# A graph layer on one core: x's rows by block, the router table by sevenths, odd place groups beside the last sums, blocks grouped from the back

## The chip, the cores and the metric

The kernel runs on one core of a Trainium2 chip. The metric is device time in microseconds (us). Engines are named as in the profile: PE (TensorE) with PEld (its weight load), DVE (VectorE), ACT (ScalarE), POOL (GpSimd), SP (SyncE); a q behind a name is that engine's sequencer, which issues DMAs, branches and drains.

## What is computed

The input is a graph of 6250 nodes with 256 features and, with both directions and a loop for each node, 206,250 edges (src, dst), sorted by dst. Cut to what matters, with layer norm written ln:

```python
edge_index = jnp.stack([src, dst])
xn = ln(x)
# 1. mean over neighbours and a linear layer; 2. linear attention over all nodes
neigh_sum = jax.ops.segment_sum(xn[src], dst, num_segments=6250)
h = jnp.concatenate([xn, neigh_sum / jnp.maximum(deg, 1.0)[:, None]], axis=-1)
out = relu(h @ W + b);  gnn = out / norm(out)
x = x + gnn + mix(xn)                      # k, v normed; (q @ (k^T v)) / N @ w_out + b_out
# 3. a router by graph attention, and four experts of which each node takes two
h = (ln(x) @ W_gat).reshape(M, 4, 4)       # loops are added to the edges again
e = leaky_relu((h * att_src).sum(-1)[src] + (h * att_dst).sum(-1)[dst], 0.2)
alpha = softmax of e over the edges of a dst
agg = segment_sum(h[src] * alpha, dst) + b_gat
scores = (ln(agg) * g + b).reshape(M, 4, 4).mean(1)
top_k(scores, 2), w = softmax of the two
x = x + sum over e of w_e * (gelu(ln(x) @ W1[e] + b1[e]) @ W2[e] + b2[e])
```

## The kernel before

Nodes stand in NB = 49 blocks of 128 (C = 7 blocks make one of NC = 7 sevenths); the router's edges stand in 128 place groups (NG) of J = 8 columns of 128 edges. The program is a row of phases. Each phase is a block (line 161) in which every engine has its own list of instructions; the engines meet at its end: POOL drains, all wait at a barrier, the semaphores are cleared (line 157), and all wait at a second one (line 158). In the trace these closing instructions carry the line at which the block ends. So lines 208, 839, 1018, 1277 and 1538 stand for the ends of the prep, slot, sum, node and router phases. Three more phases are kept for other inputs and are empty here.

- Prep (0 to 404 us): layer norm of x, the mix's products, tables. POOL gathers by line 373, one for each node block.
- Slots (404 to 517 us): where each node's edges begin; POOL gathers by line 883, again one for each block.
- Sums (517 to 1681 us), lines 1018 to 1260. The neighbour sums are one-hot products on PE, two node blocks at a time (NPAIR = 25 pairs). DVE makes one-hots, PE multiplies them to counts (line 1210), ACT copies these (line 1174), and one step later PE multiplies the counts with x's halves (`multiply`, 98 matmuls of line 1222 per pair); ACT (line 1183) and DVE (line 1126) add the halves, SP stores them (line 1072). Woven between are the place groups: for each, SP spreads 1024 destinations over the partitions (line 1078), DVE compares (`place`), PE counts equal ones (`prefix`, lines 1233 and 1236), ACT copies (line 1190), PE looks the place up (`lookup`, lines 1248 to 1250), and DVE turns it into a place (`rank`). POOL scatters edges to these places (line 1013), 8 scatters for each of the first 100 groups. A step of a pair takes PG = 5 groups; 25 steps take 125, and the last three come from `group_rest`, behind everything.
- Nodes (1683 to 1992 us), lines 1260 to 1480. POOL scatters the 224 columns left over (late). SP loads by block the neighbour sums and xn (lines 1323 and 1324), DVE takes the mean, PE turns and multiplies, ACT copies (line 1385), DVE adds to x's rows, which ACT's queue has loaded in seven pieces (line 1388). Then by sevenths the norms and the router product, at the end the two attention products over all blocks (line 1470 on) and one store of the router table (line 1328).
- Router (1997 to 3112 us), lines 1530 to 1810. POOL gathers table rows for 49 chunks, 16 indirect gathers each (line 1624); in the middle of a chunk it gathers the rows of the node block two chunks back (`gather_nodes`, line 1632). DVE works blocks off in PAIRS = 25 pairs of W = 2: scores from line 1742, node rows and sums (lines 1751 and 1753), gates, and the weighted expert outputs added to x (line 1799). PE computes the experts one pair ahead, ACT the gelu, SP stores.

The order of the work is written out by hand. `steps` runs a list of stages, each with a lag, over n steps: the first and the last steps written out, the middle as a loop of two. A wait stands in front of what needs it (`hold`), so each engine goes strictly through its own list.

## Time and profile before

| | us |
|---|---|
| median of 3 runs (3108.75 to 3121.67) | 3110.49 |
| the profiled execution | 3113.97 |
| its span | 3112.28 |
| prep, slots, sums (ends) | 404.3, 517.0, 1681.4 |
| nodes, router (ends) | 1992.4, 3111.6 |

All times below are those of the profiled execution, from the span's start. An engine's row gives its start, its length, and in square brackets how long the engine stood idle before it and who released it.

### The profile page before, as it was taken

Reading aid. Unit: us, or ns where it says so; the run is one execution under the profiler, and the core shown is the slowest. Engines: PE = TensorE matmul, PEld = TensorE weight load, DVE = VectorE, ACT = ScalarE, POOL = GpSimd, SP = SyncE. Lnnn points to the kernel's source line nnn. Section 1 sums busy time; section 2 is a strip of 40 time slices with the busy share of each in tenths; the row PEclk is TensorE's granted clock in tenths of the full one; section 3 lists DMA queues with packets and bytes.
Section 4 is the critical chain, followed back from the end, with each engine's and each line's share of the span. In section 5 each row is a group of like instructions: output and inputs, shape, how many; then the busy total and the mean of one; then the engine's idle time right before and its main releaser. Section 6 shows DMA issues by size and latency. Waiting matters only on the chain. (4 is left out here: it accounts for less than half of the span.)

```text
span 3112.3 us, 52887 instructions
## 1 busy us (share of the span) xinstructions
PE 2274.4 (73%) x16304; PEld 1723.6 (55%) x16304; DVE 1973.5 (63%) x4456; ACT 925.5 (30%) x1591; POOL 2054.1 (66%) x2078
## 2 busy tenths in 40 slices
PE   2778853888887887888884996286876677666774
PEld 1444442665555655555562885265665556555663
DVE  7887787998888888888882338224334433444335
ACT  1433302333333333333330113132223222332222
POOL 0134361777777777777775777577777777777773
PEclk7999956899999989989997995588888888888887
DMA  7512322111111111111114220311222212222221
GB/s 201 178 37 75 54 40 17 38 40 28 41 36 39 31 38 40 28 43 35 39 32 114 78 81 1 71 31 34 40 39 40 43 39 42 39 41 39 40 41 42
DMA packets 192816, 156.23 MB, mean 50 GB/s; under 512 B 95283, under 2 KB 166964, under 8 KB 192455
## 3 DMA queue, kind: packets, MB, share of 16 engines
q1 hardware_dynamic: 116135, 102.10, 13.0%
q0 software_dynamic: 67264, 43.20, 8.1%
q10 hardware_dynamic: 9216, 8.58, 0.9%
q8 instruction: 86, 1.41, 0.2%
q14 instruction: 115, 0.94, 0.1%
HBM read 121.73 MB, written 40.04 MB: 52 GB/s over the span
## 5 line engine op out<-in xcount | busy, mean ns | idle before, releaser
L1013 POOL DMA_INDIRECT router_src_sorted<-edge_src,edge_place x800 | 858.9, 1074 | 279.5 <-issue 259.9
L1624 POOL DMA_INDIRECT gather_rows<-router_table,gather_index x784 | 768.4, 980 | 239.8 <-issue 238.7
L1222 PE MATMUL ps_sums<-x_parts,counts 128*128 128x512 f16 x2450 | 637.9, 401 | 1.7 <-DVE sums L1126 1.7
L1655 PE MATMUL ps_hidden<-x1n_cols,w_sb 128*128 128x256 f32 (+1 forms) x1600 | 404.4, 418 | 301.3 <-ACT hidden L1691 295.4
L1655 PEld LDWEIGHTS ps_hidden<-x1n_cols,w_sb 128*128 128x128 f32 x1600 | 337.6, 216 | 364.2 <-ACT hidden L1691 304.4
L1174 ACT CAST counts<-ps_counts 128x800 f16<-128x800 f32 x400 | 329.6, 825 | 523.3 <-PE ps_counts L1210 513.0
L1222 PEld LDWEIGHTS ps_sums<-x_parts,counts 128*128 128x128 f16 x2450 | 314.5, 143 | 157.8 <-issue 39.0
L1742 DVE TENSOR_TENSOR slot_scores<-node_rows,slot_mask 128x328 f32<-128x328 f32 (+1 forms) x25 | 12.4, 494 | 587.8 <-DMA node_rows<-router_rows_sorted,router_starts 587.8
L1210 PE MATMUL ps_counts<-high_onehot,low_onehot 128*128 128x100 bf16 x3200 | 224.9, 216 | 190.8 <-DVE high_onehot L62 189.1
L1670 PE MATMUL ps_expert_out<-w_sb,hidden 128*128 128x256 f32 x1568 | 355.8, 380 | 0.0
L1670 PEld LDWEIGHTS ps_expert_out<-w_sb,hidden 128*128 128x128 f32 x1568 | 298.7, 191 | 50.5
L1210 PEld LDWEIGHTS ps_counts<-high_onehot,low_onehot 128*128 128x128 bf16 x3200 | 182.0, 102 | 235.7 <-issue 180.6
L62 DVE TENSOR_TENSOR low_onehot<-src_low,low_ids 128x1024 bf16<-128x1024 bf16 x400 | 273.8, 700 | 43.4 <-issue 28.9
L1013 POOL DMA_INDIRECT router_src_sorted<-attention x224 | 224.9, 1004 | 91.5 <-issue 70.7
L62 DVE TENSOR_TENSOR high_onehot<-src_high,low_ids 64x800 bf16<-64x800 bf16 x400 | 229.7, 574 | 6.3
L1691 ACT ACTIVATE hidden<-ps_hidden,b_cols 128x256 f32<-128x256 f32 (+1 forms) x400 | 158.7, 475 | 122.7 <-PE ps_hidden L1655 122.4
L639 PE MATMUL ps_kv<-wkv_cols,work 128*128 128x512 f32 x392 | 184.3, 614 | 0.0
L1699 ACT ACTIVATE node_rows<-slot_scores 128x328 f32<-128x328 f32 (+1 forms) x25 | 11.8, 471 | 483.0 <-DVE slot_scores L1747 483.0
L1190 ACT ACTIVATE places<-ps_places 128x441 f16<-128x441 f32 x128 | 69.2, 541 | 211.6 <-PE ps_places L1236 211.6
L362 POOL COPY x_parts<-x_parts_stage 128x512 f16<-128x512 f16 x49 | 30.2, 616 | 149.6 <-ACT x_parts_stage L579 149.6
L1236 PE MATMUL ps_places<-dst_high_onehot_s,dst_low_onehot_s 128*128 128x392 f16 (+7 forms) x1024 | 126.6, 267 | 0.0
L1236 PEld LDWEIGHTS ps_places<-dst_high_onehot_s,dst_low_onehot_s 128*128 128x128 f16 x1024 | 97.2, 100 | 51.4 <-issue 2.8
(302 smaller groups left out, 3654.8 us busy)
## 6 DMA issues: line engine op xcount, KB each, us to landing
dst_low_spread<-router_dst_low SPq DMA_DIRECT2D x128, 256.0 KB
router_src_sorted<-edge_src,edge_place POOLq DMA_INDIRECT x800
gather_rows<-router_table,gather_index POOLq DMA_INDIRECT x784, 2.4
router_rows_sorted<-gather_rows SPq DMA_DIRECT2D x49, 160.0 KB, 1.7
neighbour_sum<-sums SPq DMA_DIRECT2D x50, 128.0 KB, 3.0
xn_table<-x_rows SPq DMA_DIRECT2D x7, 896.0 KB
x_rows<-x_padded ACTq DMA_DIRECT2D x7, 896.0 KB, 13.6
neigh_rows<-neighbour_sum SPq DMA_DIRECT2D x49, 128.0 KB, 2.1
```

Of the source, the lines that this page charges most:

```text
L62: return nc.vector.tensor_tensor(out.rearrange("p n (w t) -> p n w t", t=2), ids.unsqueeze(2).to_broadcast([p, n, w // 2, 2]), iota.rearra ...
L639: mm = nc.tensor.matmul(pkv[:, q, half * INNER:(half + 1) * INNER], xc_[:, q, k * P:(k + 1) * P], wkv[:, k, half * INNER:(half + 1) * INNE ...
L1013: nc.gpsimd.indirect_dma_start(SL, bass.IndirectOffsetOnAxis(ap=at_, axis=0), what, None, bounds_check=CHUNKS * ROWS - 1, oob_is_err=False ...
L1174: nc.scalar.copy(at[:, q, g * G:(g + 1) * G, :].rearrange("p (k a) b -> p k (a b)", k=2), pb[:, g % 2, :, 0:G * HB]).then_inc(s["cnt_ok"], 1)
L1190: nc.scalar.activation(cp[:, q, :], pc[:, 0:(J + 1) * NB], ACT.Copy, scale=PLACE).then_inc(r["cp"], 1)
L1210: mm = nc.tensor.matmul(pb[:, g % 2, i // (G // 2), w:w + 2 * HB], ohl[:, u, c, :], ohh[:, u, c, :], start=True, stop=True)
L1222: mm = nc.tensor.matmul(pm[:, j, :], at[:, q, :, j * HB + k], xhl[:, k, :], start=k == 0, stop=k == NB - 1)
L1236: mm = nc.tensor.matmul(pc[:, (j + 1) * NB:(J + 1) * NB].rearrange("p (a b) -> p a b", b=NB), dlo[:, q, j, :], dhi[:, q, j:j + 1, 0:NB].to ...
L1624: nc.gpsimd.indirect_dma_start(row_buf[:, q, j, :], None, TAB, bass.IndirectOffsetOnAxis(ap=ix[:, c, j:j + 1], axis=0)).then_inc(got[q], 16)
L1655: mm = nc.tensor.matmul(phid[:, g % 4, (t % 2) * W * P:(t % 2) * W * P + n], w1s[:, k, t // FT, (t % FT) * P:(t % FT + 1) * P], XT[:, k, m ...
L1670: mm = nc.tensor.matmul(y_, hid[:, m % 2, e * FT + t, i * P:(i + 1) * P], w2s[:, e * FT + t, :], start=False, stop=t == FT - 1, skip_group ...
L1691: nc.scalar.activation(hid[:, m % 2, t, 0:n], phid[:, t // 2 % 4, (t % 2) * W * P:(t % 2) * W * P + n], ACT.Gelu, bias=b1c[:, t:t + 1]).th ...
```

## The change

1. Sum phase. A stage may carry a third element, and then also runs in the steps behind the last one. The place groups carry it, `group_rest` is gone, and groups 125 to 127 run in the extra step that holds the last pair's sums; `after_last` leaves out what lies past group 127.
2. Phase ends. Blocks are opened with `no_gpsimd_drain=True`, and the second barrier is asked for with semaphores only. In the program POOL has 9 drains instead of 25, the other engines 9 instead of 17 each; the one of line 157 stays, behind the first barrier.
3. Node phase. A third load of each block on SP brings x's rows, and the seven loads on ACT's queue and the wait for them go. The attention products run by sevenths, and the table is stored in seven pieces.
4. Router phase. The first pair holds block 0 alone, all others two; the last is (47, 48), where before block 48 was alone.

```diff
     def fixed(s):
-        for lag, body in stages:
-            if 0 <= s - lag < n:
+        for lag, body, *more in stages:
+            if 0 <= s - lag < n or (more and s >= n):
                 body(s - lag, (s - lag) % 2, (s - lag) // 2)
...
             nc.clear_and_free_semaphores(list(live))
-            nc.all_engine_barrier()
+            nc.all_engine_barrier(sem_only=True)
             live.clear()
         st.callback(done)
-        return st.enter_context(nc.Block())
+
+        return st.enter_context(nc.Block(no_gpsimd_drain=True))
...
-                        if after(b, 1) or c >= 0:
+                        if (after(b, 1) or c >= 0) and not after_last(b, c):
                             work(b * PG + c, (q + c) % 2, m * PG + (q * PG + c) // 2)
...
+            def after_last(b, c):
+
+                return isinstance(b, int) and b * PG + c >= NG
...
-                steps(sp, [*((0, group_steps([(0, spread)], i)) for i in range(PG)), (1, store)], NPAIR)
-                group_rest([(0, spread)])
+                steps(sp, [*((0, group_steps([(0, spread)], i), True) for i in range(PG)), (1, store)], NPAIR)
...
                     sp.dma_start(xg[:, q, :], XN[bass.ds(b * P, P), :]).then_inc(nin[q], 16)
+                    sp.dma_start(row(X, b), XP[bass.ds(b * P, P), :]).then_inc(nin[q], 16)
 
                 steps(sp, [(0, load)], NB)
-                sp.wait_ge(s["att"], 4)
-                sp.dma_start(by_block(TAB), T[:, :, :]).then_inc(s["tab_out"], 16)
-                sp.wait_ge(s["tab_out"], 16)
+                for c in range(NC):
+                    sp.wait_ge(s["att"], 4 * c + 2)
+                    sp.dma_start(by_block(TAB[c * C * P:(c + 1) * C * P, :]), T[:, c * C:(c + 1) * C, :]).then_inc(s["tab_out"], 16)
+                sp.wait_ge(s["tab_out"], 16 * NC)
...
-                for c in range(NC):
-                    act.dma_start(X[:, c * C:(c + 1) * C, :], by_block(XP[c * C * P:(c + 1) * C * P, :])).then_inc(s["x_in"], 16)
...
-                    hold(dve, nin[q], m * 32 + 32)
+                    hold(dve, nin[q], m * 48 + 48)
...
-                    if not after(b, 1):
-                        dve.wait_ge(s["x_in"], 16 * NC)
...
+        SHORT = PAIRS * W - NB
+        first = lambda m: max(0, m * W - SHORT)
+        width = lambda m: first(m + 1) - first(m)
...
-                    m, i = b // W, b % W
+                    m = (b + SHORT) // W
+                    i = b - first(m)
```

The third element is added likewise to the stages of DVE, ACT and PE, `m * W` becomes `first(m)` wherever the router phase names a pair's blocks, and the two attention products, with their chains, move into the loop over sevenths.

How the instructions move is seen in their order, here without times. SP at the end of the sum phase, before (`neighbour_sum` are the stores of the last pair's sums, `dst_low_spread` the spreads of groups 125 to 127; the register rows close the loop):

```order
L1072 DMA neighbour_sum<-sums 128x256
L35 REGISTER_ALU
L1072 ISA
L1072 DMA neighbour_sum<-sums 128x256
L81 REGISTER_ALU
L81 COMPARE_AND_BRANCH
L1072 DMA neighbour_sum<-sums 128x256 x2
L1078 DMA dst_low_spread<-router_dst_low 128x1024 x3
L1018 UNCONDITIONAL_BRANCH
```

The same place of SP after the change (lines stand two further down there):

```order
L1074 DMA neighbour_sum<-sums 128x256
L35 REGISTER_ALU
L1074 ISA
L1074 DMA neighbour_sum<-sums 128x256
L82 REGISTER_ALU
L82 COMPARE_AND_BRANCH
L1080 DMA dst_low_spread<-router_dst_low 128x1024 x3
L1074 DMA neighbour_sum<-sums 128x256 x2
L1020 UNCONDITIONAL_BRANCH
```

The three spreads have moved ahead of the two stores. PE around group 125, before: `ps_lookup` belongs to the lookup of group 124 above and of group 125 below, `ps_places` to the place products of 125; the 98 sum matmuls all stand ahead of these rows.

```order
L1250 MATMUL ps_lookup<-dst_high_onehot_s,same_low 128x49
L1233 MATMUL ps_places<-places,ident_four 128x441
L1236 MATMUL ps_places<-dst_high_onehot_s,dst_low_onehot_s 128x392
L1236 MATMUL ps_places<-dst_high_onehot_s,dst_low_onehot_s 128x343
L1236 MATMUL ps_places<-dst_high_onehot_s,dst_low_onehot_s 128x294
L1236 MATMUL ps_places<-dst_high_onehot_s,dst_low_onehot_s 128x245
L1236 MATMUL ps_places<-dst_high_onehot_s,dst_low_onehot_s 128x196
L1236 MATMUL ps_places<-dst_high_onehot_s,dst_low_onehot_s 128x147
L1236 MATMUL ps_places<-dst_high_onehot_s,dst_low_onehot_s 128x98
L1236 MATMUL ps_places<-dst_high_onehot_s,dst_low_onehot_s 128x49
L1248 MATMUL ps_lookup<-place_base,dst_low_onehot_cols 128x49
```

PE after the change, around the place products of group 126 (`ps_sums` are the sum matmuls of the last pair):

```order
L1221 MATMUL ps_sums<-x_parts,counts 128x512 x12
L1232 MATMUL ps_places<-places,ident_four 128x441
L1235 MATMUL ps_places<-dst_high_onehot_s,dst_low_onehot_s 128x392
L1235 MATMUL ps_places<-dst_high_onehot_s,dst_low_onehot_s 128x343
L1235 MATMUL ps_places<-dst_high_onehot_s,dst_low_onehot_s 128x294
L1235 MATMUL ps_places<-dst_high_onehot_s,dst_low_onehot_s 128x245
L1235 MATMUL ps_places<-dst_high_onehot_s,dst_low_onehot_s 128x196
L1235 MATMUL ps_places<-dst_high_onehot_s,dst_low_onehot_s 128x147
L1235 MATMUL ps_places<-dst_high_onehot_s,dst_low_onehot_s 128x98
L1235 MATMUL ps_places<-dst_high_onehot_s,dst_low_onehot_s 128x49
L1221 MATMUL ps_sums<-x_parts,counts 128x512 x7
```

The 98 sums are cut into pieces of 12, 12, 6, 12, 7, 12, 6 and 31, and lookups and place products stand between them. SP at the end of its node loop, before:

```order
L1323 ISA
L1323 DMA neigh_rows<-neighbour_sum 128x256
L1324 ISA
L1324 DMA xn_again<-xn_table 128x256
L81 REGISTER_ALU
L81 COMPARE_AND_BRANCH
L1328 DMA router_table<-router_rows 128x49x20
```

And after:

```order
L1321 ISA
L1321 DMA neigh_rows<-neighbour_sum 128x256
L1322 ISA
L1322 DMA xn_again<-xn_table 128x256
L1323 ISA
L1323 DMA x_rows<-x_padded 128x256
L82 REGISTER_ALU
L82 COMPARE_AND_BRANCH
L1328 DMA router_table<-router_rows 128x7x20 x7
```

A third transfer per block stands in SP's loop, and seven table stores stand where there was one.

## Rows read from the trace of the kernel before

**Rows 1.** The page's chain that ended last, shares of the span by line.

```profile
POOL gather_rows L1624 25%; POOL node_rows L1632 1%; DVE x_rows L1799 0%; DVE node_sums L1753 0%; DMA node_rows<-router_rows_sorted,router_starts 0%; DVE node_rows L1751 0%; DMA gather_index<-router_src_sorted 0%; DVE node_max L1746 0%; DVE slot_scores L1742 0%; DVE slot_scores L1744 0%; DVE slot_scores L1743 0%; DVE slot_scores L1747 0%; ACT node_rows L1699 0%; ACT router_stats L1701 0%; DVE node_sums L1755 0%
```

**Rows 2.** By source line: ns min/median/max, first and last start; phase ends.

```profile
L208 POOLq DRAIN  x1: 4723/4723/4723, 383.3 to 383.3; - x1
...
L839 POOLq DRAIN  x1: 6046/6046/6046, 485.6 to 485.6; - x1
...
L1018 POOLq EVENT_SEMAPHORE  x2: 17/17/17, 1681.2 to 1681.3; - x2
...
L1018 POOLq DRAIN  x1: 785/785/785, 1667.8 to 1667.8; - x1
...
L1277 POOLq COMPARE_BRANCH  x1: 38/38/38, 1982.9 to 1982.9; - x1
L1277 POOLq DRAIN  x1: 9123/9123/9123, 1983.0 to 1983.0; - x1
...
L1277 SPq COMPARE_BRANCH  x1: 38/38/38, 1981.8 to 1981.8; - x1
...
L1538 POOLq DRAIN  x1: 7947/7947/7947, 3070.2 to 3070.2; - x1
...
L157 POOLq DRAIN  x8: 71/96/177, 404.3 to 3111.6; - x8
```

**Rows 3.** POOL's scatters: timeline, and groups by line from 1834.2 to 1981.

```profile
1652.63 0.97 POOL L1013 DMA_INDIRECT router_src_sorted<-edge_src,edge_place  x1 [2.96 <-issue]
...
1662.87 0.97 POOL L1013 DMA_INDIRECT router_src_sorted<-edge_src,edge_place  x1 [0.31 <-issue]
...
L1013 POOL DMA_INDIRECT router_src_sorted<-attention x111 | 112.4, 1013 | 36.5 <-issue 36.5
```

**Rows 4.** Timeline, end of the sum phase.

```profile
1639.41 21.34 PE L1222 MATMUL ps_sums<-x_parts,counts 128*128 128x512 f16 x98 [1.71 <-DVE sums L1126]
...
1660.79 0.39 ACT L1183 ACTIVATE sum_high<-ps_sums 128x256 f32<-128x256 f32 x1 [10.19 <-PE ps_sums L1222]
...
1662.05 7.82 SPq L1078 DMA_DIRECT2D dst_low_spread<-router_dst_low  x3
...
1666.94 0.69 DVE L62 TENSOR_TENSOR dst_low_onehot_s<-edge_dst_low,low_ids 128x1024 f16<-128x1024 bf16 x1 [5.31 <-DMA dst_low_spread<-router_dst_low]
```

**Rows 5.** Windows: one group's place products, one lookup (length, busy, clock).

```profile
1629.33:1630.49 1.16, 1.16 (x10) 1.00 0.02 0
1631.97:1632.98 1.01, 0.98 (x26) 1.00 0.04 8
```

**Rows 6.** The page's DMA issues: count, KB each, median us to landing.

```profile
neighbour_sum<-sums SPq DMA_DIRECT2D x50, 128.0 KB, 3.0
...
neigh_rows<-neighbour_sum SPq DMA_DIRECT2D x49, 128.0 KB, 2.1
```

**Rows 7.** Node phase: DMA issues 1683 to 1720, source line 1385, window (GB/s last).

```profile
neigh_rows<-neighbour_sum SPq DMA_DIRECT2D x4, 128.0 KB, 5.6
...
L1385 ACT COPY node_cols<-ps_turn x49: 586/586/587, 1716.1 to 1870.8; 128x512 f32<-128x512 f32 x49
...
1690.00:1710.00 20.00, 0.00 (x0) 0.00 (x0) 0.56 (x2) 0.00 (x0) 15.38 (x16) 0.50 1.22 302
```

**Rows 8.** Timeline, end of the router phase.

```profile
3054.87 0.95 POOL L1632 DMA_INDIRECT node_rows<-router_rows_sorted,router_starts  x1 [0.30 <-issue]
...
3069.90 0.95 POOL L1632 DMA_INDIRECT node_rows<-router_rows_sorted,router_starts  x1 [4.08 <-DMA router_rows_sorted<-gather_rows]
...
3074.20 0.50 DVE L1742 TENSOR_TENSOR slot_scores<-node_rows,slot_mask 128x328 f32<-128x328 f32 x1 [17.84 <-DMA node_rows<-router_rows_sorted,router_starts]
...
3089.18 4.12 DVE L1799 SCALAR_TENSOR_TENSOR x_rows<-ps_expert_out,gates,x_rows 128x256 f32<-128x256 f32 x8
...
3094.00 0.33 DVE L1742 TENSOR_TENSOR slot_scores<-node_rows,slot_mask 128x164 f32<-128x164 f32 x1
...
3105.25 2.05 DVE L1799 SCALAR_TENSOR_TENSOR x_rows<-ps_expert_out,gates,x_rows 128x256 f32<-128x256 f32 x4
```

More of the change, by code:

```diff
@@ L66, in steps @@
 def steps(eng, stages, n):
-    most = max(lag for lag, _ in stages)
+    most = max(lag for lag, *_ in stages)
     def fixed(s):
-        for lag, body in stages:
-            if 0 <= s - lag < n:
+        for lag, body, *more in stages:
+            if 0 <= s - lag < n or (more and s >= n):
                 body(s - lag, (s - lag) % 2, (s - lag) // 2)
@@ L82, in steps @@
         for u in range(2):
-            for lag, body in stages:
+            for lag, body, *_ in stages:
                 c = first + u - lag
@@ L1052, in body @@
                         c = i - lag
-                        if after(b, 1) or c >= 0:
+                        if (after(b, 1) or c >= 0) and not after_last(b, c):
                             work(b * PG + c, (q + c) % 2, m * PG + (q * PG + c) // 2)
                 return body
-            def group_rest(stages):
-                for t in range(NPAIR * PG, NG + max(lag for lag, _ in stages)):
-                    for lag, work in stages:
-                        if t - lag < NG:
-                            work(t - lag, (t - lag) % 2, (t - lag) // 2)
+            assert NPAIR % 2 == 1 and NPAIR * PG <= NG and NG + 1 <= (NPAIR + 1) * PG
+            def after_last(b, c):
+                return isinstance(b, int) and b * PG + c >= NG
             @block.sync
@@ L1157, in _ @@
                     if i < PG and g >= (3 * i + 3) // 2:
-                        stages.append((0, group_steps(work, i)))
+                        stages.append((0, group_steps(work, i), True))
                         i += 1
@@ L1161, in _ @@
                 steps(dve, [*stages, (1, sums)], NPAIR)
-                group_rest(work)
                 dve.wait_ge(r["po"], NG)
@@ L1468, in _ @@
                         nc.vector.tensor_copy(T[:, d * C:(d + 1) * C, 0:GW], ph[:, d % 2, 0:C * GW].rearrange("p (b g) -> p b g", b=C)).then_inc(s["h_ok"], 1)
[L1469 to L1473 removed]
+                        dve.wait_ge(s["h_ok"], d + 1)
+                        link = chain(dve, s["att"], d, 4)
+                        some = slice(d * C, (d + 1) * C)
+                        for k, to in ((0, T[:, some, GW:PAY]), (1, AD[:, some, :])):
+                            link(TT(ta[:, some, :], T[:, some, 0:GW], att[:, k, :].unsqueeze(1).to_broadcast([P, C, GW]), ALU.mult))
+                            link(nc.vector.tensor_reduce(to, ta[:, some, :].rearrange("p b (h e) -> p b h e", e=NE), AX, ALU.add))
         def shift_of_max(st):
@@ L1655, in hidden @@
                                 mm = nc.tensor.matmul(phid[:, g % 4, (t % 2) * W * P:(t % 2) * W * P + n], w1s[:, k, t // FT, (t % FT) * P:(t % FT + 1) * P],
-                                                      XT[:, k, m * W * P:m * W * P + n], start=k == 0, stop=k == KD - 1)
+                                                      XT[:, k, first(m) * P:first(m) * P + n], start=k == 0, stop=k == KD - 1)
                         mm.then_inc(h_ps, 1)
@@ L1661, in outputs @@
                     for i in range(width(m)):
-                        b = m * W + i
+                        b = first(m) + i
                         if b >= 2:
@@ L1729, in _ @@
                     w, q = width(m), m % 2
-                    blk = slice(m * W, m * W + w)
+                    blk = slice(first(m), first(m) + w)
                     rows = nodes[:, q, 0:w, :].rearrange("p b (k c) -> p b k c", c=PAY)
@@ L1795, in _ @@
                     for i in range(w):
-                        b = m * W + i
+                        b = first(m) + i
                         dve.wait_ge(y_ps, b + 1)
```

18 lines of the change are left out of this document (5 added, 13 removed).

## The prediction

> **What bounds the kernel now.** I read the page first: the chain of waits [rows 1] is the reader's first stop. A quarter of the span is POOL issuing gathers in the router phase (lines 1538 on), which the change leaves in number and order up to one regrouping, so the bulk of the time stays; the change touches phase ends. So I read next, phase by phase, what the last engine does before the closing barrier, in the answers by source line and in timelines. There are four places to see.
>
> The sum phase ends at 1681.2 [rows 2]. Its last pair's sums run on TensorE from 1639.4 without a break, and only behind them SP issues the last three spreads at 1662.05; VectorE waits 5.31 us for the first of them and then works through three place groups alone [rows 4]. POOL's scatters had all landed by the start of its drain at 1667.8 [rows 2].
>
> The node phase ends on POOL. Its wait for the last scatter's landing ends at 1982.9, then one DRAIN takes 9.12 us, until 1992.15; SP's last wait, for the table store, had ended at 1981.8, 1.1 us earlier than POOL's [rows 2].
>
> The router phase ends on VectorE: pair 23 (blocks 46, 47) starts at 3074.20, when block 47's rows have landed, and block 48 alone comes behind it [rows 8].
>
> The drains themselves: each is as long as the indirect transfers issued since POOL last cleared its ring are many. In the scatter loops POOL stands still once for 2.96 us, against 0.31 elsewhere; the node phase's stop leaves 111 of its 224 scatters behind it, so a stop comes each 113, and that is where the count starts anew [rows 3]. The sum phase has seven such stops, of which the last stands in the rows, at 1652.63; from it to the last scatter at 1662.87, at 0.97 + 0.31 each, are nine. The drain of 1277 comes behind 111 (9.12 us), that of 1018 behind nine (0.785) [rows 2]: 0.082 and 0.087 for one transfer. Behind 49 (lines 373 and 883, one for each node block) that makes 4.1; the drains of 208 and 839 took 4.72 and 6.05 [rows 2], and I put the rest, 0.6 and 1.9, to the operation ahead still running.
>
> **The change part by part.** The sum is made against the profiled execution, 3113.97 us (span 3112.28 and 1.7 around it), which is 3.5 us above the median of 3110.49.
>
> A. Odd place groups beside the last sums. Nothing is added or removed: the three spreads are issued before the two stores, and groups 125 to 127 are woven into the 98 sum matmuls. New end on TensorE: 21.34 for the sums [rows 4], 3 x 1.16 for the place products and 4 x 1.01 for the lookups [rows 5] make 28.9 from 1639.41. One wait is added: spread 125 goes out at about 1640.1, behind the store of the pair before, and lands 4.9 us later, as the one at 1662.05 did by 1666.94 [rows 4]; with 0.69 and some 0.4 for two one-hots it is ready at 1646.1, where TensorE gets with 24 sums and a lookup by 1645.6. Half a microsecond, so 1668.8. Queued behind that wait are the remaining sums, which is why it counts. Then one half of the sums on ACT (0.39 [rows 4]) and the other on VectorE (as long, an estimate from ACT's), 0.1 of hand-over, a store that lands after 3.0 [rows 6], and about 0.3 to the barrier: 1673.0 against 1681.2, -8.1 us. Bounds: POOL's landing at 1667.8 plus its 0.8 drain is a floor, so no better than -12; if the sums wait some 1.4 us for each of the three groups, about the length of a place product and its copy, -4.
>
> B. Blocks grouped from the back. The work is the same; the single block now goes first, and pair 23 (45, 46) needs block 46, gathered at 3054.87, not 47, gathered at 3069.90 [rows 8]. From that issue to VectorE's start is 4.3 us (3069.90 to 3074.20), so pair 23 starts at 3059.2 if the pair before is done, which the 17.84 us of waiting ahead of 3074.20 says. A pair takes 19.1 us (3074.20 to 3089.18 + 4.12), and 0.7 us passes from there to the next pair's first score (3093.30 to 3094.00): 3079.0. The last block's gather, issued next after 3069.90, has landed by then. A two-block chain of 19.1 ends at 3098.1, where before the single one ended at 3105.25 + 2.05 = 3107.30 [rows 8]: -9.2, and I take -9.5, since the first pair being narrow spares POOL a little contention early. What is late next is VectorE itself. TensorE must deliver block 48's output by 3096 and can start it once block 46 is mixed at 3078. Bounds -8 and -10.5.
>
> C. Barriers without drains on four engines, at eight phase ends: -0.5 (bounds -1.2 and +0.5), of the size of the short drains of POOL at line 157 [rows 2] where nothing is to clear.
>
> D. POOL's drain at block ends goes. It is exposed only in the node phase: at 208 and 839 POOL is done early, at 1018 by 12 us, and at 1538 it ends at 3078.1, 33 us ahead of the phase's end [rows 2]. Falling away it gives -9.1. But then the 98 transfers of the first two phases stay in the ring. By 113 a stop, the sum phase's stops move and remain seven, and the node phase gets two, not one: +2.7. Net -6.4 (bounds -9.1 and 0).
>
> E. Node phase. x's rows come per block on SP, 49 transfers of 128 KB instead of seven of 896 KB on ACT, the attention products by sevenths (24 more small VectorE operations) and the table in seven stores. The first turn starts at 1716.1 [rows 7] and would come earlier, and the last store would be a seventh of the size. None of it shows: 224 scatters and their landing hold the phase until 1982.9. Nothing, as long as SP's path stays under POOL's; below I price that. The Trainium skill, "DMA: Bandwidth & Descriptors", section "Issuing engines are not separate DMA queues", says that transfers share the same 16 engines whichever engine issues them. By it moving x from ACT's queue to SP's gains no bandwidth, which would leave E at nothing too; that rows 7 show 5.6 us to landing while the seven loads run beside the block loads agrees.
>
> Sum: -8.1 - 9.5 - 0.5 - 6.4 = -24.5, which is 3089.5 against the profiled execution and 3086 against the median.
>
> **The rivals.** 1. The drain moves instead of going. One drain stays on POOL, that of line 157 where the semaphores are cleared, and it comes behind the phase's first barrier. Today it finds an empty ring and takes 71 to 177 ns [rows 2]. If the ring's clearing falls to whichever drain comes first, it takes the same 9.1 us in the node phase, and what was hidden becomes exposed: 4.1 after prep, 4.1 after line 839's block, 0.8 after the sums, and at the end of the program what remains of 7.95 less the last gather still running: 2.6 to 6.0, I take 6. D is then +15.0 in place of -6.4, total -3.1: 3107 against the median. For it: the length goes strictly by the count, so clearing is real work, and nothing clears in between (4 us of waiting between the last scatter at 1662.87 and line 1018's drain at 1667.8 did not shorten it: nine entries cost 0.785). Against it: the ring is also cleared with no drain at all, in the 2.7 us stops of the scatter loops, so a drain is not the only thing that can. The Trainium skill, "Perfetto Trace Analysis", section "Sequencer-only Instruction (DRAIN, etc)", says that such an instruction's span begins when its semaphores are satisfied and covers its execution alone. By that the 9.12 us are the drain's own work and not a wait, which speaks for this rival; the trace agrees so far, the drain begins 0.1 us after the wait ended [rows 2].
>
> 2. SP's loop becomes the bound (slower). The loop runs at (1870.8 - 1716.1) / 48 = 3.22 us a block [rows 7], set by TensorE, with two buffers: a block is loaded once the block two before is turned. Issue, mean and turn of a block are, as an estimate, one period of now, 3.22, and the landing comes on top, over two periods: with 2.1 us [rows 6] that is (3.22 + 2.1) / 2 = 2.66, below TensorE's 3.22. If the third transfer brings the landing to 5.6 us, as for the first four blocks when x was loading [rows 7], a block takes 4.41: 49 x 1.19 = +58 us on SP's path. Of the 32 us between the phase's start and the first turn half may come back (16; bounds 0 and 32), and 1 us of slack stands against POOL: +41, which with -24.5 is 3127 against the median. It decides from a landing of about 3.9 us, a period of 3.57. Against it: 384 KB in 3.22 us is 122 GB/s, and while x was loading the engines moved 302 GB/s [rows 7].
>
> 3. The sums' gain fails: waits on the spreads or on ACT between the woven pieces eat A, or a lower TensorE clock in them; then -16 to -20, 3092. A partial case, on the forecast's side.
>
> **How the numbers follow.** Forecast (D as computed, with small misses), 0.55; rival 1, 0.25; rival 3, 0.10; rival 2, 0.07; anything else slower 0.03. The likeliest alone would be 3079 (the ends of A, B, C and D) to 3096. With rival 1 taken in, 3079 to 3111. 0.5%, some 15.6 us, is about what a measurement of this kernel can tell from no change; the forecast is beyond it by 9, and rival 1 within it. Faster: 0.55 x 0.9 and most of rival 3, 0.57; within: rival 1, the weak end of the forecast and of rival 3, 0.34; slower 0.09.
>
> **What would show it.** POOL's drains: no long drain anywhere shows D right; one of 9 us where line 157's stood, behind the first barrier of the node phase, and 4 us ones after the first two phases, show rival 1. Two stops of 3 us among the 224 late scatters show the ring left full. The sum phase 8 us shorter, with the last sum's end near 1668 and no idle over 1 us on TensorE from 1639 on, shows A. The last pair starting near 20 us behind the pair before, and 9 us less from the last gather to the end, show B. A period above 3.6 us of the copies that turn the blocks shows rival 2. The prediction is wrong if the time is above 3111 or below 3079.

## The result, and the profile after

The changed kernel takes 3088.98 us in the median of five runs (3081.23 to 3091.81), the kernel before 3110.49 (3108.48 to 3121.67, five runs). The ratio is 0.9908, with a 95% interval of 0.9889 to 0.9927: faster by 0.7 to 1.1%. The profiled execution took 3087.84 us, its span 3086.1, against 3113.97 and 3112.28.

Where the 26 us between the two spans lie is read phase by phase. The table gives the length of each phase from one clearing of the semaphores to the next (line 157 before, 158 after), in us:

| phase | before | after | difference |
|---|---|---|---|
| prep | 404.5 | 412.3 | +7.8 |
| slots | 112.7 | 112.8 | +0.1 |
| sums | 1164.3 | 1153.4 | -10.9 |
| nodes | 309.0 | 297.2 | -11.8 |
| router | 1114.2 | 1102.6 | -11.7 |
| three empty phases and the end | 7.6 | 7.9 | +0.3 |

The ends of the phases stand in the answers by source line (ns min/median/max, first and last start), as [rows 2] and [rows 7] do for before:

```profile
L1020 SPq COMPARE_BRANCH  x1: 38/38/38, 1678.0 to 1678.0; - x1
...
L1275 POOLq EVENT_SEMAPHORE  x2: 17/17/17, 1977.5 to 1977.6; - x2
...
L1275 SPq COMPARE_BRANCH  x1: 38/38/38, 1955.6 to 1955.6; - x1
...
L1275 POOLq COMPARE_BRANCH  x1: 38/38/38, 1977.3 to 1977.3; - x1
...
L158 POOLq DRAIN  x8: 66/86/167, 412.1 to 3085.6; - x8
...
L1385 ACT COPY node_cols<-ps_turn x49: 586/586/587, 1696.3 to 1851.3; 128x512 f32<-128x512 f32 x49
```

In the node phase (line 1275) no DRAIN stands between POOL's last wait at 1977.3 and its signal at 1977.5, and the eight drains at the clearings take 66 to 167 ns, as they did before. SP's last wait ends 21.7 us ahead of POOL's. The turning copies run at (1851.3 - 1696.3) / 48 = 3.23 us a block, as in [rows 7], and begin 15.8 us after the phase's start, where it was 32.5.

The late scatters in POOL's timeline, as [rows 3]; the first row stands behind the phase's one stop, the second is the last scatter:

```profile
1831.01 0.97 POOL L1015 DMA_INDIRECT router_src_sorted<-attention  x1 [2.98 <-issue]
...
1975.15 0.97 POOL L1015 DMA_INDIRECT router_src_sorted<-attention  x1 [0.30 <-issue]
```

The groups by line from 1831 to 1977:

```profile
L1015 POOL DMA_INDIRECT router_src_sorted<-attention x111 | 111.6, 1005 | 36.5 <-issue 36.5
```

One stop, 111 scatters ahead of the end, behind the 113th of the phase, exactly as before: the count begins anew at the phase's start, though nothing was drained at length. POOL's last wait ends 1.2 us after the last scatter's issue is over (1975.15 + 0.97); before it was 2.6 us (its last scatter was issued at 1979.27, and the wait ended at 1982.9).

The end of the sum phase, timeline, as [rows 4]:

```profile
1644.87 2.78 PE L1221 MATMUL ps_sums<-x_parts,counts 128*128 128x512 f16 x12 [1.71 <-DVE sums L1127]
...
1646.19 8.37 SPq L1080 DMA_DIRECT2D dst_low_spread<-router_dst_low  x3
...
1651.64 0.69 DVE L62 TENSOR_TENSOR dst_low_onehot_s<-edge_dst_low,low_ids 128x1024 f16<-128x1024 bf16 x1 [6.59 <-DMA dst_low_spread<-router_dst_low]
...
1652.76 0.35 PE L1232 MATMUL ps_places<-places,ident_four 128*128 128x441 f16 x1 [1.88 <-DVE dst_high_onehot_s L62]
...
1666.96 6.89 PE L1221 MATMUL ps_sums<-x_parts,counts 128*128 128x512 f16 x31
```

The woven tail runs on TensorE from 1644.87 to 1673.85, with one wait of 1.88 us for group 125's one-hots, and the phase ends when the last store has landed at 1678.0 (SP's wait of line 1020 above). The tail from the first of the 98 sums to the clearing is 33.6 us, and was 42.1.

The end of the router phase, timeline, as [rows 8]:

```profile
3038.25 0.95 POOL L1633 DMA_INDIRECT node_rows<-router_rows_sorted,router_starts  x1 [0.31 <-issue]
...
3042.17 0.50 DVE L1743 TENSOR_TENSOR slot_scores<-node_rows,slot_mask 128x328 f32<-128x328 f32 x1 [22.46 <-DMA node_rows<-router_rows_sorted,router_starts]
...
3053.86 0.94 POOL L1633 DMA_INDIRECT node_rows<-router_rows_sorted,router_starts  x1 [3.39 <-DMA router_rows_sorted<-gather_rows]
...
3062.08 0.50 DVE L1743 TENSOR_TENSOR slot_scores<-node_rows,slot_mask 128x328 f32<-128x328 f32 x1
3077.09 4.12 DVE L1800 SCALAR_TENSOR_TENSOR x_rows<-ps_expert_out,gates,x_rows 128x256 f32<-128x256 f32 x8
```

Pair (45, 46) starts 3.9 us after block 46's gather, pair (47, 48) 19.9 us later without a wait, and VectorE ends at 3081.21. From block 47's gather to the clearing it is 31.9 us; before it was 41.9.

### The profile page after: what moved, and what is told of

Read it like the earlier page. It is cut to its first block and busy times, and to the rows that moved or that the text cites. A ratio compares the mean times of both kernels' runs of the same rounds, so it can differ in the third digit from the quotient of the medians.

```text
span 3086.1 us, 53067 instructions
## 1 busy us (share of the span) xinstructions
PE 2274.0 (74%) x16304; PEld 1721.6 (56%) x16304; DVE 1976.6 (64%) x4480; ACT 925.3 (30%) x1591; POOL 2054.3 (67%) x2078
## 5 line engine op out<-in xcount | busy, mean ns | idle before, releaser
L1656 PE MATMUL ps_hidden<-x1n_cols,w_sb 128*128 128x256 f32 (+1 forms) x1600 | 401.0, 416 | 293.6 <-ACT hidden L1692 287.7
L641 PE MATMUL ps_kv<-wkv_cols,work 128*128 128x512 f32 x392 | 191.9, 636 | 0.0
L1700 ACT ACTIVATE node_rows<-slot_scores 128x328 f32<-128x328 f32 (+1 forms) x25 | 11.8, 471 | 475.1 <-DVE slot_scores L1748 475.1
```

The source lines that it names most:

```text
L641: mm = nc.tensor.matmul(pkv[:, q, half * INNER:(half + 1) * INNER], xc_[:, q, k * P:(k + 1) * P], wkv[:, k, half * INNER:(half + 1) * INNE ...
L1656: mm = nc.tensor.matmul(phid[:, g % 4, (t % 2) * W * P:(t % 2) * W * P + n], w1s[:, k, t // FT, (t % FT) * P:(t % FT + 1) * P], XT[:, k, f ...
```

## The experiments

Each kernel's trace is read by the same marks, in us. "Sums" is from the phase's start to the first of the last pair's 98 sums, "tail" from there to the clearing; "scatters" from the first late scatter to the last, "landing" from the end of the last one's issue to the end of POOL's wait, "drain" POOL's drain behind it; "gathers" from the first table gather to that of block 47's rows, and "end" from there to the clearing.

| kernel | prep | sums | tail | scatters | landing | drain | gathers | end |
|---|---|---|---|---|---|---|---|---|
| before | 404.5 | 1122.3 | 42.1 | 294.6 | 2.6 | 9.12 | 1070.1 | 41.9 |
| changed | 412.3 | 1119.8 | 33.6 | 293.5 | 1.2 | none | 1068.3 | 31.9 |
| phase ends only | 412.1 | 1126.1 | 41.9 | 295.7 | 2.9 | none | 1066.8 | 42.1 |
| place groups only | 416.4 | 1127.0 | 33.4 | 293.6 | 5.4 | 9.12 | 1067.7 | 42.0 |
| pairs only | 413.1 | 1127.3 | 42.6 | 294.0 | 5.0 | 9.12 | 1066.5 | 31.9 |
| node edits only | 410.9 | 1126.2 | 41.8 | 291.8 | 1.2 | 9.12 | 1067.6 | 42.0 |
| changed, again | 409.1 | 1123.4 | 34.1 | 291.9 | 1.2 | none | 1067.0 | 31.9 |
| changed, old ends | 414.1 | 1122.4 | 32.9 | 293.1 | 1.2 | 9.12 | 1068.4 | 32.1 |

### One part at a time

Phase ends only:

```diff
-            nc.all_engine_barrier()
+            nc.all_engine_barrier(sem_only=True)
...
-        return st.enter_context(nc.Block())
+        return st.enter_context(nc.Block(no_gpsimd_drain=True))
```

> The kernel before with the two edits of the phase ends alone (no drain of POOL at block ends, second barrier by semaphores only). Theory 1 (the clearing of the ring falls away and nothing is paid later): the node phase, 308.99 us from one clearing of the semaphores to the next, gets 9.2 to 9.4 us shorter, with one stop of 3.0 us among its 224 scatters, behind the 113th, as before; nothing else moves by over 0.6 us but for prep's own scatter; in all -9.5. Theory 2 (my prediction's term D: the ring stays full and is cleared later in stops): two stops in the node phase, -6.4. A side question: prep was 7.8 us longer in the one trace of the changed kernel (412.3 against 404.5). If the edits of the phase ends do that, it is near 412 here; if it is scatter of the TensorE clock, it may lie anywhere from 400 to 413 in this and the next three.

Measured: 3115.06 us against 3120.71 for the kernel before on that chip, ratio 0.9968 (0.9948 to 0.9988). The drain is gone, the node phase is 301.2 us long, and one stop stands behind the 113th late scatter. Theory 1 holds and theory 2 falls: nothing is paid later. The phase is 7.8 us shorter than in the first trace and not 9.2 to 9.4, since its scatters took 1.1 us longer there and their landing 0.3. Prep is 412.1 us here, so the side question needs the next kernels.

Place groups only:

```diff
-                steps(sp, [*((0, group_steps([(0, spread)], i)) for i in range(PG)), (1, store)], NPAIR)
-                group_rest([(0, spread)])
+                steps(sp, [*((0, group_steps([(0, spread)], i), True) for i in range(PG)), (1, store)], NPAIR)
```

(and the same on DVE, ACT and PE, with the new `steps`).

> The kernel before with the place groups 125 to 127 beside the last sums alone. Theory 1: from the first of the last pair's 98 sums to the end of the sum phase 33.6 us as in the changed kernel, against 42.06 before: -8.5, less the 0.8 us drain that stands at the end again if POOL is the last there: -7.7. Theory 2 (the gain of this phase, 10.9 us in the two traces, is in part owed to the other edits or to the clock): the tail gives less than 7. The node phase stays at 309, the drain of 9.1 us in it; the router phase at 1114.

Measured: 3116.57 us, ratio 0.9981 (0.9964 to 0.9998). The tail is 33.4 us: -8.6, all of it without the other edits, and POOL's drain is not the last there. Theory 1 holds.

Pairs only:

```diff
-        width = lambda m: min(W, NB - m * W)
+        SHORT = PAIRS * W - NB
+        first = lambda m: max(0, m * W - SHORT)
+        width = lambda m: first(m + 1) - first(m)
```

(and `first(m)` for `m * W` wherever a pair's blocks are named).

> The kernel before with node blocks grouped from the back alone. Theory 1: from the gather of block 47's rows to the end of the phase 31.9 us as in the changed kernel, against 41.9 before, and from the first table gather to block 47's gather 1070.1 us or up to 1.8 less: the router phase -10.0 to -11.8. Theory 2 (part of those 11.7 us is owed to the missing drain of POOL, which shares a port with VectorE at the end, or to the table's earlier store): -8 to -9.5 here.

Measured: 3110.15 us, ratio 0.9958 (0.9941 to 0.9976). The end is 31.9 us, -10.0, without the other edits: theory 1 holds. The gathers take 1066.5 us, but in the kernels that leave the pairs alone they take 1066.8 to 1070.1 too: the 1.8 us between the first two traces are scatter, not the change.

Node edits only:

```diff
-                for c in range(NC):
-                    act.dma_start(X[:, c * C:(c + 1) * C, :], by_block(XP[c * C * P:(c + 1) * C * P, :])).then_inc(s["x_in"], 16)
...
+                    sp.dma_start(row(X, b), XP[bass.ds(b * P, P), :]).then_inc(nin[q], 16)
```

(and the attention products and the table's store by sevenths).

> The kernel before with the node phase's edits alone (x's rows by block on SP, attention products and table store by sevenths). Theory 1 (hidden, term E of the prediction): SP and VectorE are done 20 us earlier, near 1957, the node phase stays at 309 us and the time unchanged within 1 us. Theory 2: the 224 scatters (294.6 us from the first to the last) and the landing of the last (3.6 us) get shorter because the whole table's store no longer runs beside the last ones: 293.5 and 2.2 as in the changed kernel, -2.5 us. Rival 2 of the prediction (SP's loop becomes the bound) would show a period of the turning copies above 3.6 us; in the changed kernel it is to be read beside this one.

Measured: 3115.27 us, ratio 0.9975 (0.9959 to 0.9990). Theory 1, which was my prediction's, falls: the node phase is 304.7 us, against 310.7 and 310.8 in the two kernels before this one, which leave it alone, and 309.0 in the first trace. The landing is 1.2 us and not 2.6 to 5.4 (the expectation counts it from the start of the last scatter's issue, 1 us earlier than the table). The rest lies in the scatters: in the table they take 293.6 to 295.7 us in the four kernels without the node edits and 291.8 to 293.5 in the four with them, 1.9 less on average; what in the edits does that was not tested.

The four preps lie between 410.9 and 416.4, with and without the edits of the phase ends. The granted TensorE clock goes with it, in the window 20 to 404 (length, busy time of PE, PEld, DVE, ACT and POOL, clock, share of the DMA engines, GB/s); first the kernel before with its 404.5 us, then the place groups alone with 416.4:

```profile
20.00:404.00 384.00, 280.35 (x1342) 166.79 (x1342) 293.02 (x754) 139.33 (x311) 96.43 (x147) 0.90 0.36 96
```

```profile
20.00:404.00 384.00, 282.97 (x1318) 165.10 (x1318) 291.61 (x754) 137.53 (x309) 96.62 (x147) 0.87 0.37 96
```

Each clock is a mean over the two levels, which stand alone in [rows 5] (1.00, 2.4 GHz) and [rows 7] (0.50, 1.2 GHz). A matmul takes 0.209 us on average in the first window (280.35 / 1342) and 0.215 in the second, 2.8% longer, and the phase is 2.9% longer. So the 7.8 us in prep are not the change's; they go with the clock, and what sets it stays open. Two later kernels, one of them the changed one with another grouping, had 404.2 and 404.9.

### Together, and with the old ends

> The changed kernel once more, beside the others on one chip. Each theory: by the stages of the single-part runs (tail of the sums -8.5, tail of the router phase -10.0, drain -9.3, node edits -2.6 to -6) the parts together give -30 to -34 us against the kernel before on the same chip, a ratio of 0.989 to 0.991. If the parts overlap (two of them shorten the same wait), the total is smaller than that sum: above 0.992.

Measured: 3084.02 us against 3128.71 for the kernel before on that chip, ratio 0.9870 (0.9845 to 0.9895), lower than in the first comparison and than the 0.989 to 0.991 expected. In stages the parts add: -8.0 (tail), -10.0 (end), -9.15 (drain, with what starts it) and -1.5 to -4.2 (landing), some -29 to -31 us; no two of them shorten the same wait. The rest of the 40 us of this ratio is not in these marks; the kernel before ran at a lower mean clock in most of its runs there (0.849 to 0.857, against 0.856 to 0.862 for the changed one), and why is open. Its three runs at 0.856 and 0.857 took 3114.5 to 3118.1 us, 30 to 34 above the changed kernel's median, near what the stages give.

The changed kernel with the phase ends as before:

```diff
-            nc.all_engine_barrier(sem_only=True)
+            nc.all_engine_barrier()
...
-        return st.enter_context(nc.Block(no_gpsimd_drain=True))
+        return st.enter_context(nc.Block())
```

> The changed kernel with the phase ends as before (POOL drains at every block's end, second barrier in full). Theory 1 (the drain was exposed in the node phase alone): a 9.1 us drain stands at the node phase's end, the phase is 306 us long, and the time is 9 to 10 us above the changed kernel's. In the sum phase POOL's nine scatters behind its last stop give a drain of 0.8 us, hidden or not according to who is last. Theory 2 (with the sums and the node phase faster, the drains of other phases are exposed too, since POOL is now near the last in the sum phase): 10.5 us or more.

Measured: 3101.13 us, ratio 0.9925 (0.9898 to 0.9953). By source line of POOL, as above:

```profile
L1274 POOLq COMPARE_BRANCH  x1: 38/38/38, 1980.4 to 1980.4; - x1
L1274 POOLq DRAIN  x1: 9123/9123/9123, 1980.6 to 1980.6; - x1
```

The same 9123 ns stand there as in [rows 2]. No other drain is exposed: the tail of the sums is 32.9 us. By the time alone theory 2 would hold; the trace is as theory 1 has it. Of its 14 us over the changed kernel's repeated trace, 5 lie in prep and 1.2 in the scatters. The times lie 17 us apart, more than the trace shows, and with four and five runs and a prep that moves by 12 us I leave that open. Part of it goes with the clock: the five runs of the changed kernel, in both comparisons, at a mean clock of 0.856 to 0.858 took 3087.8 to 3091.8 us, and the four here, at 0.856 and 0.857, 3100.1 to 3103.3, some 12 us more.

### The block before the last pair

The tail is now VectorE's chain from block 46's rows on. If block 46 went alone, VectorE should be free when the last rows land:

```diff
-        first = lambda m: max(0, m * W - SHORT)
+        first = lambda m: min(m * W, NB - 3) if m < PAIRS - 1 else NB - 2 if m < PAIRS else NB
...
-                    m = (b + SHORT) // W
+                    m = b // W if b < NB - 2 else PAIRS - 1
```

> The changed kernel with the single block as the last group but one: pairs up to (44, 45), then block 46 alone, then (47, 48). Theory (the tail is VectorE's chain from block 46's rows on): block 46 alone takes some 14 us from its rows instead of 19.8 for the pair (45, 46), so VectorE is free again when the rows of 47 and 48 land, and the last pair starts on them, 4 to 5 us sooner than now: from block 47's gather to the end of the phase 27.2 us instead of 31.9. Rival (TensorE or ACT must have the last pair's hidden values and outputs ready, and is late): 29 to 32 us, no gain.

Measured: 3084.24 us, ratio 0.9880 (0.9855 to 0.9905), no different from the changed kernel beside it. From block 47's gather to the clearing it is 30.4 us: 1.5 gained, of the 4.7 expected, inside the rival's 29 to 32. Timeline of the end:

```profile
3038.03 0.33 DVE L1743 TENSOR_TENSOR slot_scores<-node_rows,slot_mask 128x164 f32<-128x164 f32 x1 [2.56 <-DMA node_rows<-router_rows_sorted,router_starts]
...
3040.57 0.84 ACT L1692 ACTIVATE hidden<-ps_hidden,b_cols 128x256 f32<-128x256 f32 x2 [0.89 <-PE ps_hidden L1656]
3041.43 1.28 ACT L1700 ACT_TABLE_LOAD   x1
...
3043.09 0.84 DVE L1752 TENSOR_TENSOR node_rows<-node_rows 128x656 f32<-128x656 f32 x1 [3.15 <-ACT node_rows L1700]
...
3049.73 0.95 POOL L1633 DMA_INDIRECT node_rows<-router_rows_sorted,router_starts  x1 [0.30 <-issue]
...
3055.19 0.50 DVE L1743 TENSOR_TENSOR slot_scores<-node_rows,slot_mask 128x328 f32<-128x328 f32 x1 [0.34 <-DMA node_rows<-router_rows_sorted,router_starts]
```

Two things take the rest. ACT still works at the last pair's hidden values when block 46's exponential is wanted, so VectorE waits 3.15 us for it, where the pair in the changed kernel waited 0.54. And when VectorE is free it waits another 0.34 us for block 48's rows, 5.5 us after their gather. With the first alone mended VectorE would be free some 2.6 us earlier and wait so much longer for these rows. So this grouping has little left to give; no other was run.

### What a drain costs, and what begins the count anew

The kernels of this section and the next ran once each; what is read of them are their traces.

The changed kernel with a drain of POOL in the middle of the late scatters:

```diff
                     scatter(late_place[:, t:t + 1], late_src[:, t:t + 1], late_ok)
+                    if t == 55:
+                        pool.drain()
```

> The changed kernel with one drain of POOL behind the 56th of the 224 late scatters. Theory 1 (a drain clears the ring entry by entry at 0.083 us, and the stop of 3 us is the ring full after 113): the drain takes 4.6 us, and the stop moves from behind the 113th to behind the 169th scatter, which is past the end: no stop in the node phase, which gets 1.9 us longer. Theory 2 (the stop comes by a count that a drain does not touch): drain of 4.6 us and the stop still behind the 113th, 4.6 us longer. Theory 3 (a drain costs by what is under way, not by count): well under 1 us or about the 1.2 us of a landing.

(The expectation counts wrongly in one place: the 169th scatter is not past the end, there are 224.) POOL's timeline:

```profile
1758.14 0.97 POOL L1015 DMA_INDIRECT router_src_sorted<-attention  x1 [0.30 <-issue]
1764.55 0.97 POOL L1015 DMA_INDIRECT router_src_sorted<-attention  x1 [5.44 <-issue]
...
1913.80 0.97 POOL L1015 DMA_INDIRECT router_src_sorted<-attention  x1 [2.98 <-issue]
```

And the drain by source line:

```profile
L1310 POOLq DRAIN  x1: 19948/19948/19948, 1743.8 to 1743.8; - x1
```

The drain's row begins at 1743.8, while POOL is still issuing scatters queued ahead of it, until 1759.11; it ends at 1763.77. So 4.66 us of it are the drain's own, for 56 transfers: 0.083 each, beside the 0.082 of the 111 in [rows 2]. The stop comes 113 scatters after the drain. Theory 1 holds in its mechanism, theories 2 and 3 fall.

Instead of the drain, a wait for the landing and the clearing of one unused semaphore in the way the phase ends do it:

```diff
+                    if t == 55:
+                        pool.wait_ge(late_ok, 16 * 56)
+                        nc.clear_and_free_semaphores([nc.alloc_semaphore(name="unused")])
```

> The changed kernel, which behind the 56th late scatter waits for its landing and then clears one unused semaphore in the way the phase ends do (the drain of 0.1 us that stands there, and the clearing). Theory 1 (that drain restarts POOL's count of transfers without clearing entry by entry, which is why leaving out the long drains cost nothing later): the pair takes well under 1 us beside the landing of 1 to 3 us, and the stop of 3 us lies behind 113 more scatters, the 169th of the phase. Theory 2 (something else at a phase's end, the barrier, restarts it): the stop lies behind the 113th.

POOL's timeline, and the drain by source line:

```profile
1766.27 0.97 POOL L1015 DMA_INDIRECT router_src_sorted<-attention  x1 [2.24 <-DMA router_src_sorted<-attention]
...
1916.23 0.99 POOL L1015 DMA_INDIRECT router_src_sorted<-attention  x1 [2.97 <-issue]
```

```profile
L1311 POOLq DRAIN  x1: 59/59/59, 1765.4 to 1765.4; - x1
```

The drain that stands there takes 59 ns, and the stop again comes 113 scatters later. So a wait for the landing, the short drain and the clearing of semaphores, which were tried together, begin the count anew without the phase end's barrier and pay nothing for each transfer. All three were there before the change as well, with the long drain between the wait and the short one. The wait alone did not spare the long drain its work: all 111 transfers had landed before the 9.12 us began [rows 2]. Which of the three begins the count anew was not tested one by one.

### What delays the last scatter's landing

The changed kernel with a second store of the whole table, once 216 scatters have landed:

```diff
+                sp.wait_ge(late_most, 16 * (LATE - 8))
+                sp.dma_start(by_block(TAB), T[:, :, :]).then_inc(s["tab_out"], 16)
+                sp.wait_ge(s["tab_out"], 16 * (NC + 1))
```

(the first 216 scatters signal `late_most`, the last eight `late_ok`).

> The changed kernel, with the whole router table stored a second time once the first 216 late scatters have landed, so that this store lies beside the last eight, as the one store of the kernel before did. Theory 1 (a store of the whole table beside the last scatters delays their landing): POOL's wait for the landing ends 2.6 to 5.4 us after the last scatter's issue has ended, as in the kernel before and its relatives, and not 1.2 as in the changed kernel; the last eight scatters, some 1.28 us apart, stay so. Theory 2 (the shorter wait has another cause, less work on VectorE or x's rows): 1.2 us. The phase ends later in any case, by the second store's own landing.

The timeline of SP and POOL, and POOL's signal behind its wait by source line:

```profile
1973.17 0.36 SPq L1333 DMA_DIRECT2D router_table<-router_rows  x1
...
1981.20 0.97 POOL L1015 DMA_INDIRECT router_src_sorted<-attention  x1 [0.30 <-issue]
```

```profile
L1311 POOLq EVENT_SEMAPHORE  x1: 17/17/17, 1986.8 to 1986.8; - x1
```

POOL's wait for the last eight ends at 1986.8, 4.6 us after 1982.17, against 1.2 without the store. Theory 1 holds. What the store does is seen in the view of the DMA engines for the kernel with the place groups alone, from the store's issue on (busy tenths of the 16 engines in 40 slices, then the store's size and landing):

```profile
DMA  0019888999999999999999999622000000000000
...
DMA packets 6544, 0.51 MB, mean 36 GB/s; under 512 B 6544, under 2 KB 6544, under 8 KB 6544
...
router_table<-router_rows SPq DMA_DIRECT2D x1, 490.0 KB, 13.2
```

490 KB go out in packets of 80 bytes (6272 of the 6544 in the window), and the 16 engines are on average eight tenths busy or more in 22 slices of 0.35 us: 7.8 us, at some 60 GB/s. A scatter issued meanwhile lands later, and how much goes with the store's place: issued 10.0 us ahead of the last scatter's end (the kernel before) or 11.3 (phase ends only), it left a landing of 2.6 and 2.9 us, issued 8.7 to 9.0 us ahead (place groups only, pairs only, and the second store here) one of 4.6 to 5.4.

Which of the two node edits takes the store away from there? First x's rows alone, in the kernel before:

```diff
+                    sp.dma_start(row(X, b), XP[bass.ds(b * P, P), :]).then_inc(nin[q], 16)
...
-                    if not after(b, 1):
-                        dve.wait_ge(s["x_in"], 16 * NC)
```

> The kernel before with x's rows loaded by block on SP and no other edit. If the table's store beside the last scatters is what the node edits took away: VectorE's last product comes some 10 to 17 us earlier than 286.7 us after the phase's start, the store moves off the last scatters, and their landing falls to 1.2 us. If it needs the sevenths: VectorE stays near 286 and the landing at 2.6 to 5.4.

Measured: VectorE's last product 269.3 us after the phase's start, against 286.7, the store issued 26.7 us ahead of the last scatter's end, landing 1.2 us. SP's and POOL's timelines, and POOL's wait by source line:

```profile
1956.20 0.38 SPq L1329 DMA_DIRECT2D router_table<-router_rows  x1
...
1981.89 0.97 POOL L1013 DMA_INDIRECT router_src_sorted<-attention  x1 [0.30 <-issue]
...
L1277 POOLq COMPARE_BRANCH  x1: 38/38/38, 1984.0 to 1984.0; - x1
```

Then the sevenths alone:

```diff
-                sp.dma_start(by_block(TAB), T[:, :, :]).then_inc(s["tab_out"], 16)
+                for c in range(NC):
+                    sp.wait_ge(s["att"], 4 * c + 2)
+                    sp.dma_start(by_block(TAB[c * C * P:(c + 1) * C * P, :]), T[:, c * C:(c + 1) * C, :]).then_inc(s["tab_out"], 16)
```

> The kernel before with the attention products and the table's store by sevenths and no other edit. If x's loads alone hold the phase's head, VectorE ends 3 to 5 us earlier than 286.7, and the last seventh's store is over before the last scatter at 295: landing 1.2 us. If the landing needs x's move, 2.6 to 5.4 us.

Measured: VectorE's last product at 289.8 us, so 3 us later and not earlier: the products take 7.7 us of VectorE in 28 operations, against 4.0 in four. But only the last seventh's store is left then, issued 5.6 us ahead of the last scatter's end and over 2.6 us ahead of it: landing 1.2 us, by the same views:

```profile
1934.29 56.88 SPq L1329 DMA_DIRECT2D router_table<-router_rows  x7
...
1995.45 0.97 POOL L1013 DMA_INDIRECT router_src_sorted<-attention  x1 [0.30 <-issue]
...
L1277 POOLq COMPARE_BRANCH  x1: 38/38/38, 1997.6 to 1997.6; - x1
```

Either edit is enough.

## Why the prediction came out as it did

The forecast was 3086 and the time is 3088.98; the range held it. The sum behind it was -24.5 us, and the terms stand as follows.

- **A, the sums' tail: -8.1 forecast, -8.5 measured.** The end came the way it was worked out, but two pieces were off and cancelled. The wait for spread 125 was 1.88 us and not 0.5, because the spread went out at 1646.2, 1.3 us after the first sum and not 0.7, and took 5.4 us to land. The work on TensorE was 27.1 us and not 28.9: place products and lookups next to other matmuls took less than alone [rows 5].
- **B, the tail of the router phase: -9.5 forecast, -10.0 measured,** in each kernel that has the grouping. The steps were right: rows 3.9 us after the gather (4.3), pairs 19.9 us apart (19.8), no wait for TensorE ahead of the last pair. The 0.3 us I added for less contention early is not to be told from the scatter of the gathers.
- **C, barriers: -0.5 forecast, +0.3 measured** over the empty phases, where the barriers stand alone. The sign was wrong, inside the bounds: dropping the drains on four engines gives nothing.
- **D, the drain: -6.4 forecast, -9.15 measured.** This step failed by its second half. The drain went, as forecast; the +2.7 for a second stop did not come. I had taken the 98 transfers of the first phases to stay in the ring. The trace of the kernel before could not tell a long drain from the short one behind it, since both stood at each phase's end. The kernel with the clearing in the middle shows that the count begins anew without the long one.
- **E, the node edits: 0 forecast, -1.5 in the landing measured against the first trace and -3.9 to -4.2 against the two others, and 1 to 2 us more in the scatters.** This step failed too. "224 scatters and their landing hold the phase" was right, but I took the landing as given. It was 2.6 us because the whole table's store lay beside it [rows 2]: SP's last wait ended 1.1 us ahead of POOL's, and I read that as a transfer that is hidden, where it was one in the way. With the store moved away, the landing takes 1.2 us.
- **Prep: nothing forecast, +7.8 in the first trace.** That is scatter which goes with the clock, 404 to 417 us over fourteen traces, and about as large as any single term.

**The rivals.** Rival 1 (the drain moves behind the barrier): its sign to look for was a long drain where line 157's stood; the eight there take 66 to 167 ns. It is wrong. The Trainium skill, "Perfetto Trace Analysis", section "Sequencer-only Instruction (DRAIN, etc)", which I weighed for it, has the span of such an instruction cover its execution alone. The trace agrees at the node phase's end, where the wait before the drain had emptied POOL's queue. For the drain among the scatters the measurement differs: 15.3 of its 19.9 us are scatters still being issued ahead of it. So it is with the drains of lines 208 and 839, as I had supposed: a copy ran on until 0.6 us into the first and a reduction until 2.0 us into the second, and 4.1 us of each are left, for 49 transfers. Rival 2 (SP's loop becomes the bound): the period is 3.23 us, it is wrong; the head of the phase got 16.8 us shorter, where I had set 16. Rival 3 (the woven sums lose their gain): 1.9 us of waiting came, and no more.

In parts, then, the changed kernel is 29 to 32 us faster and not 24.5, without the scatters' share; the first comparison's medians are 21.5 apart, and its ratio says 28.6 (0.0092 of 3110.49). That the median came within 3 us of the forecast is luck in part: D gave 2.8 us and E at least 1.5 more than their terms, and the scatter between runs hid it.

## What to carry to other kernels

Ask of every wait at a phase's end what else the DMA engines carry in its last microseconds: a store that ends just ahead of the wait need not be hidden, it may be what lengthens the wait. A long instruction at a phase's end that only clears up is worth leaving out, if a kernel can show that nothing is paid for it later. And a forecast by phases is checked by phases: here the one total hid two failed steps and a clock that moved prep by 12 us.

## What was not expected of the hardware

POOL's drain after indirect transfers costs some 0.083 us for each of them (4.66 us for 56, 9.12 for 111), even when all of them have landed, as the 111 had. A wait for the landing with the short drain and the clearing of semaphores, where that drain takes 0.06 us, begins anew the count by which the scatters stop once in 113. A store of 490 KB in packets of 80 bytes keeps the 16 DMA engines on average at least eight tenths busy for 7.8 us, and delays the landing of a scatter of 128 elements from 1.2 to as much as 5.4 us. The prep phase, with the same work in all fourteen kernels, takes 404 to 405 us at a mean granted clock of 0.90 and 412 to 417 at 0.87.
